# The set-up stage of a two-layer graph network joined to its scatter stage, with three scatter tables for four

### What does this kernel compute?

```python
gathered = edge_weight[:, None] * x[dst]
agg = segment_sum(gathered, src, 3125)
x = layernorm(x + relu(agg @ K + bias))                  # first layer
m = relu(concat([x[src], x[dst], edge_attr]) @ eW1 + eb1) @ eW2 + eb2
agg = segment_sum(m, dst, 3125)
h = x + relu(concat([x, agg]) @ nW1 + nb1) @ nW2 + nb2
x = layernorm(x + layernorm(h))                          # with gamma, beta inside
```

### What was edited?

The block of set-up becomes the head of the scatter stage's block. x is loaded in five transfers into the part of M that is not yet in use, K and x @ K go through the scatter stage's PSUM, and the result lies in `aggd`, from which five stores write it to DRAM. The zeroing of M is divided between VectorE and ScalarE, and only its first five of 25 rows are zeroed at the start; the tables are filled from these, each fill issued behind one of the x @ K copies. The tables are three; scatters 0 to 5 use only two of them. Of the 28 digit batches 8 stay in the head, and 20 are spread over groups k = 2 to 30. The 188 dense tiles lie in steps 8 to 131 (before: 0 to 143), four steps to a group. The weight moves from the wide one-hot to the narrow one, and the wide one is made for four tiles at once. The copies of the transposed M go to ScalarE, the sums of blocks to VectorE, which adds the bias there instead of having it in table 0. The final stage's weights get their space later and are loaded in pieces.

```diff
-TABLES = 4
+TABLES = 3
+GT = 2
...
-    P1 = 36
+    P1 = 33
+    DSTART = 8
+    ZF = 5
+    ZV = 13
+    FILL = 2
+    CONST_STEPS = 11
...
-                    over_blocks(sp, body)
-                    sp.wait_ge(s_zero, 1)
-                    for r in range(TABLES // 2, TABLES):
-                        sp.dma_start(table[r].rearrange("(p n) c -> p n c", p=P),
-                                     zero[:, None, :].broadcast_to([P, TR // P, D])).then_inc(s_tables[r], 16)
-                    sp.wait_ge(s_w, 16)
-                    sp.wait_ge(s_deg, 2)
-                    sp.dma_start(deg_d.rearrange("o (k r) -> (o k) r", r=W), degr[:, :]).then_inc(s_chk, 16)
-                    sp.wait_ge(s_chk, 32)
...
-                    pool.memset(M[:, :, :], 0.0).then_inc(s_m, 1)
...
-                    for b in range(n_tiles // DB):
-                        if b >= 2:
-                            dve.wait_ge(s_cnt, b - 1)
-                        cols = slice(b * DB, (b + 1) * DB)
-                        dve.tensor_tensor(lohot[:, b % 2, :, :], iotab[:, None, 0:W].broadcast_to([P, DB, W]),
-                                          lo[:, cols][:, :, None].broadcast_to([P, DB, W]), ALU.is_equal)
-                        dve.tensor_tensor(hihot[:, b % 2, :, :], iotab[:, None, 0:NK].broadcast_to([P, DB, NK]),
-                                          hi[:, cols][:, :, None].broadcast_to([P, DB, NK]), ALU.is_equal).then_inc(s_digit, 1)
-                    dve.wait_ge(s_cnt, n_tiles // DB)
-                    dve.tensor_copy(degc[:, :], ps_d[0:W, 0:NK]).then_inc(s_deg, 1)
-                    dve.wait_ge(s_cnt, n_tiles // DB + 1)
-                    dve.tensor_copy(degr[:, :], ps_t[0:NK, 0:W]).then_inc(s_deg, 1)
-                    dve.wait_ge(s_m, 1)
...
+        FW = TR // P // FILL * D
+        fill_after = {4: 0, 12: 1, 24: 2}
+        clear_after = {6: 0, 10: 1, 13: 2, 16: 3, 18: 4, 21: 5}
...
-            dense_at.setdefault(t * SUB1 // ND, []).append(t)
+            dense_at.setdefault(DSTART + t * (SUB1 - DSTART) // ND, []).append(t)
...
+        x_order = [*range(1, NI), 0]
+        DB = 14
+        NDB = n_tiles // DB
+        HEAD_DB = 8
+        deg_at = {2 + (b - HEAD_DB) * 3 // 2: b for b in range(HEAD_DB, NDB)}
+        DEG_END = max(deg_at)
+
+
+        table_of = [i % 2 for i in range(6)] + [2 - (i - 6) % 3 if TABLES == 3 else i % TABLES for i in range(6, 4 * NQD)]
+        last_of = [max([z for z in range(i) if table_of[z] == table_of[i]], default=-1) for i in range(4 * NQD)]
...
+                    xt = M[:, ZV:NB, :].rearrange("p h d -> p (h d)")[:, 0:NI * 2 * NPI].rearrange("p (i c n) -> p i c n", c=2, n=NPI)
+
                     @block.sync
                     def _(sp):
-                        sp.dma_start(xkd[:, :, :], xk_d[0:DM, :].rearrange("(k p) c -> p k c", p=P)).then_inc(d_xk, 16)
-                        for k in range(NQD):
+                        xT = a["xT"].rearrange("(c p) n -> p c n", p=P)
+
+                        def load_x(i):
+                            g = x_order[i]
+                            sp.dma_start(xt[:, i, :, :], xT[:, :, g * NPI:(g + 1) * NPI]).then_inc(s_xt[i], 16)
+
+                        sp.dma_start(chk[:, :, :], a["dst_row"].rearrange("o (p g e) -> (o p) g e", g=4, e=P)).then_inc(s_chk, 16)
+                        sp.dma_start(dci[:, :], a["dst_col"]).then_inc(s_dst, 16)
+                        sp.dma_start(kw[:, :, :], a["K"].rearrange("(c p) n -> p c n", p=P)).then_inc(s_kw, 16)
+                        load_x(0)
...
+                        for i in range(1, NI):
+                            load_x(i)
+                        sp.dma_start(w_c[:, :], a["w_col"]).then_inc(s_w, 16)
...
+                        rows(0)
+                        rows(1)
+                        sp.wait_ge(m_tab0, 3)
+                        for g in range(NI):
+                            sp.wait_ge(s_xst[g], 16)
+                        for k in range(NQD):
+                            t = ND + 4 * k
+                            if k >= 2:
+                                rows(k)
...
+                            if k == 1:
+                                sp.dma_start(xkd[:, :, :], xk_d[0:DM, :].rearrange("(k p) c -> p k c", p=P)).then_inc(d_xk, 16)
+                            if k == DEG_END + 5:
+                                sp.wait_ge(s_deg, 2)
+                                sp.dma_start(deg_d.rearrange("o (k r) -> (o k) r", r=W), degr[:, :]).then_inc(s_chk, 16)
+                            if k == NQD - 1:
+                                sp.wait_ge(s_chk, 32)
...
+                        dve.memset(M[:, 0:ZF, :], 0.0).then_inc(s_zero, 1)
...
+                        for b in range(HEAD_DB):
+                            digits(b)
+                        dve.wait_ge(s_w, 16)
...
-                                dve.tensor_tensor(hot[:, r, :, :], iota[:, None, 0:SW].broadcast_to([P, 4, SW]),
-                                                  relP[:, 4 * k:4 * k + 4][:, :, None].broadcast_to([P, 4, SW]), ALU.is_equal)
-                            dve.tensor_scalar(same[:, r, j, :], srow[:, r, j, :], src_c[:, t:t + 1], w_c[:, t:t + 1],
-                                              ALU.is_equal, ALU.mult).then_inc(q_hot, 1)
-                            dve.scalar_tensor_tensor(junk[:, j, :], srow[:, r, j, :], src_c[:, t:t + 1], tri[:, :], ALU.is_equal,
+                                dve.tensor_tensor(one[:, r, :, :], iota[:, None, 0:SW].broadcast_to([P, 4, SW]),
+                                                  relP[:, 4 * k:4 * k + 4][:, :, None].broadcast_to([P, 4, SW]),
+                                                  ALU.is_equal).then_inc(q_one, 1)
+                                dve.tensor_tensor(same[:, r, :, :], srow[:, r, :, :],
+                                                  src_c[:, t:t + 4][:, :, None].broadcast_to([P, 4, P]), ALU.is_equal)
+                                dve.wait_ge(q_one, k + 1)
+                                dve.tensor_tensor(hot[:, r, :, :], one[:, r, :, :],
+                                                  w_c[:, t:t + 4][:, :, None].broadcast_to([P, 4, SW]), ALU.mult).then_inc(q_hot, 1)
+                            dve.scalar_tensor_tensor(junk[:, j, :], srow[:, r, j, :], src_c[:, t + j:t + j + 1], tri[:, :], ALU.is_equal,
...
+                            else:
+                                dve.wait_ge(s_m, NB - ZV + 1)
+                                for r in range(TABLES):
+                                    dve.wait_ge(s_tables[r], 16)
...
+                            if s == 4:
+                                dve.memset(M[:, ZF:ZV, :], 0.0).then_inc(s_m, 1)
+                            if j == 1 and k in deg_at:
+                                digits(deg_at[k])
...
+                        act.wait_ge(s_zero, 1)
+                        zeros = M[:, 0:ZF, :].rearrange("p h c -> p (h c)")[:, 0:FW]
+
+                        def fill(r):
+                            act.dma_start(table[r].rearrange("(p a n) c -> p a (n c)", p=P, a=FILL),
+                                          zeros[:, None, :].broadcast_to([P, FILL, FW])).then_inc(s_tables[r], 16)
+
+                        def cleared(j):
+                            act.copy(M[:, ZV + j, :], M[:, 0, :]).then_inc(s_m, 1)
+
+                        for j in (9, 10, 11):
+                            cleared(j)
+                        for b in range(NB):
+                            act.wait_ge(s_xmm, b + 1)
+                            act.copy(aggd[:, x_order[b // BPI] * BPI + b % BPI, :], ps_m[:, b % 4, 0:D]).then_inc(s_xcp, 1)
+                            if b in fill_after:
+                                fill(fill_after[b])
+                            if b in clear_after:
+                                cleared(clear_after[b])
...
+                        def turned(u):
+                            n = len(blocks[4 * u:4 * u + 4]) * P
+                            act.wait_ge(d_tr, u + 1)
+                            if u >= 3:
+                                act.wait_ge(d_gm, 4 * (u - 2))
+                            act.copy(mt[:, u % 3, 0:n], ps_k[:, u % 2, 0:n]).then_inc(d_mt, 1)
...
+                        def xk_group(i):
+                            pe.wait_ge(s_xt[i], 16)
+                            for z in range(BPI):
+                                b = i * BPI + z
+                                if b >= 4:
+                                    pe.wait_ge(s_xcp, b - 3)
+                                for c in range(2):
+                                    mm = pe.matmul(ps_m[:, b % 4, 0:D], xt[:, i, c, z * P:(z + 1) * P], kw[:, c, :], start=c == 0,
+                                                   stop=c == 1)
+                                mm.then_inc(s_xmm, 1)
...
+                        for i in range(NI):
+                            xk_group(i)
```

(17 more changed lines are left out.)

### What does the profiler show before the change?

One profiled execution on the slowest core, in us unless ns is written; L12 is line 12 of the kernel. 1 busy time (PEld: TensorE's weight loads), 2 busy tenths in 40 slices (PEclk: granted clock), 3 DMA queues, 4 the chain that ended last, 5 costly groups with the idle time before them and its releaser, 6 DMA issues. The chain is left out here.

```text
span 1435.6 us, 20865 instructions
## 1 busy us (share of the span) xinstructions
PE 1173.3 (82%) x4757; PEld 534.2 (37%) x4757; DVE 827.9 (58%) x2329; ACT 610.8 (43%) x1354; POOL 813.2 (57%) x695
## 2 busy tenths in 40 slices
PE   5546767868798928895999999979988888699996
PEld 3443433323366613342222222222233333255554
DVE  7687767868854526544555555635555555323345
ACT  1104554544422202233666666646766776311000
POOL 6104888877887722335777777746766664023222
PEclk9756787877999968997999999989999999899998
DMA  9806888787887758887999999979899999212210
GB/s 323 274 1 125 127 127 124 117 149 118 125 126 112 102 118 273 288 279 221 304 286 273 271 272 267 284 231 268 251 272 261 267 259 239 67 58 68 72 39 31
DMA packets 171855, 268.00 MB, mean 187 GB/s; under 512 B 22844, under 2 KB 107325, under 8 KB 171724
## 3 DMA queue, kind: packets, MB, share of 16 engines
q0 software_dynamic: 62832, 136.02, 43.1%
q1 hardware_dynamic: 102060, 123.62, 30.1%
q10 hardware_dynamic: 6832, 6.95, 1.4%
HBM read 199.97 MB, written 66.52 MB: 186 GB/s over the span
## 5 line engine op out<-in xcount | busy, mean ns | idle before, releaser
L1261 POOL DMA_INDIRECT gat_ma<-A_scratch,sci x392 | 374.5, 955 | 178.8 <-issue 97.5
L1379 PE MATMUL ps_p_ma<-rhs_ma,lhs_ma 128*128 128x512 f32 x784 | 407.2, 629 | 55.7 <-DMA lhs_ma<-in_eaT 34.8
L797 POOL DMA_INDIRECT table_scratch<-msg_q,idx_q x204 | 318.2, 1560 | 145.8 <-ACT msg_q L701 85.0
L1344 ACT ACTIVATE gat_ma<-gat_ma 128x512 f32<-128x512 f32 x392 | 240.7, 622 | 165.3 <-DVE gat_ma L1283 165.2
L1283 DVE TENSOR_TENSOR gat_ma<-ps_p_ma,gat_ma 128x512 f32<-128x512 f32 x392 | 259.0, 680 | 10.2 <-PE ps_p_ma L1379 9.8
L1379 PEld LDWEIGHTS ps_p_ma<-rhs_ma,lhs_ma 128*128 128x128 f32 x784 | 124.2, 191 | 294.2 <-DVE gat_ma L1283 137.7
L732 PE MATMUL ps_k_d<-kr_d,lw_d 128*128 128x250 f32 (+3 forms) x376 | 160.9, 551 | 69.9 <-DVE M L648 35.5
L1301 DVE TENSOR_TENSOR sumT<-ps_t_ma,sumT 128x128 f32 x264 | 75.0, 284 | 134.9 <-PE ps_t_ma L1398 132.2
L732 PEld LDWEIGHTS ps_k_d<-kr_d,lw_d 128*128 128x128 f32 x376 | 76.8, 236 | 136.7 <-issue 90.9
L1390 PE MATMUL ps_a_ma<-gat_ma,hot_ma 128*32 128x512 f32 x784 | 104.6, 606 | 1.9 <-ACT gat_ma L1344 1.9
L680 ACT ACTIVATE sq_d<-iotaK,nlo 128x128 f32<-128x128 f32 x188 | 74.0, 394 | 57.8 <-PEq L322 57.8
(11 more groups left out here) (150 smaller groups left out, 1475.8 us busy)
## 6 DMA issues: line engine op xcount, KB each, us to landing
rhs_ma<-B_scratch SPq DMA_DIRECT2D x132, 128.0 KB, 6.4
srow_q<-in_src_row SPq DMA_DIRECT2D x51, 256.0 KB, 3.9
part<-table_scratch SPq DMA_DIRECT2D x20, 640.0 KB, 6.2
drow_ma<-in_dst_row SPq DMA_DIRECT2D x98, 128.0 KB
lhs_ma<-in_eaT SPq DMA_DIRECT2D x98, 128.0 KB, 6.5
table_scratch<-zero SPq DMA_DIRECT2D x2, 3328.0 KB, 19.8
win_q<-xk_scratch SPq DMA_DIRECT2D x204, 32.0 KB
A_scratch<-ao SPq DMA_DIRECT2D x25, 256.0 KB, 3.6
```

The lines of the kernel that those rows point to most:

```text
L797: pool.indirect_dma_start(table[i % TABLES][:, :], bass.IndirectOffsetOnAxis(ap=idx[:, s:s + 1], axis=0), msg[:, s, :], None, compute_op=A ...
L1261: pool.indirect_dma_start(gat[:, t % NGAT, :], None, A_d[:, :], bass.IndirectOffsetOnAxis(ap=sci[:, t:t + 1], axis=0)).then_inc(m_gat[t % ...
L1344: act.activation(gat[:, t % NGAT, :], gat[:, t % NGAT, :], ACT.Relu).then_inc(m_relu, 1)
L1379: pe.matmul(ps_p[:, t % 4, :], lhs[:, t % (4 * NQ), :], rhs[:, b % 4, :], start=True, stop=True).then_inc(m_prod, 1)
```

### What were the times without the change?

| stretch (us of the span) | what | PE busy | DVE busy | ACT busy | POOL busy | DMA share | GB/s |
|---|---|---|---|---|---|---|---|
| 0 to 123 | set-up, up to the first scatter | 63.53 | 90.58 | 16.04 | 31.17 | 0.58 | 190 |
| 123 to 514 | 204 scatters, dense tiles | 307.20 | 268.97 | 161.82 | 317.83 | 0.81 | 121 |
| 533 to 640 | tables read back, node tensors | 85.81 | 63.67 | 30.82 | 33.77 | 0.82 | 279 |
| 640 to 1340 | messages | 633.72 | 356.56 | 392.37 | 405.67 | 0.82 | 229 |
| 1340 to 1436 | final stage | 83.01 | 46.50 | 9.72 | 24.71 | 0.14 | 45 |

### What happened to the run time?

Faster: a run takes 2.6% less time than it did.

The changed kernel took 1394.07 us (1392.21 to 1400.99 in 4 runs) against 1432.06 us before: a ratio of 0.9743, with a 95% interval of 0.97 to 0.9786. The profiled execution took 1393.28 us, with a span of 1391.5 us, 44.1 us less than the span before. Three rows of the tile views answer to the earlier trace rows and show the next stages; the second and third come from the views of `part` and `ps_ab` (duration ns min/median/max, first and last start).

A forecast was written before the change was run, and what follows sets the result against it. It took GpSimd's scatters to bound the scatter stage, behind a 122.6 us set-up without scatters. From 1432 us, 62 removed, 16 given back and 6 saved in reading gave 1380 us, range 1352 to 1408.

The forecast's parts named there:

- The start, forecast at 60 us: Set-up ahead of the scatter stage: first scatter at 60 us, set by x @ K and its stores landing; 62 us removed.
- The give-back inside the scatter stage: Scatter stage: 16 us given back, 12 us at 0.06 us a scatter and 4 us for first six and busier dense groups.
- The 12 us put down to three tables: Scatter stage: 0.06 us a scatter, 12 us in all, since three tables allow a scatter 5.5 us to land, four 7.4.
- The rival forecast of 1486 us: Scatter stage: landings of 7.3 us make each scatter 2.45 us instead of 1.85, 122 us more; slower was given 0.05.
- The 4 us for the first six scatters and the busier groups: Scatter stage: 4 us more for the first six scatters, with 3.7 us each to land, and the busier dense groups.
- Reading three tables instead of four, counted as 6 us: Stage that reads the tables: 3.3 MB less at 279 GB/s saves at most 12 us, counted as 6.

The follow-up runs named there:

- A second kernel with the same head: The changed kernel with the final stage's weights loaded in one burst at group 49 of the message stage, as before the change; 1393.73 us, ratio 0.9712.

### Why the prediction came out as it did

- **The outcome.** The time was forecast at 1380 us, within 1352 to 1408, and was 1394.07. The main cause of the gain is that a serial set-up was taken off the front of a stage that GpSimd's scatters bound: the first scatter starts at 64.2 us and not at 122.6. With all 28 batches of digit operations (VectorE's comparisons that count the node degrees) kept ahead of the scatters, the start is still at 81.6 us and the kernel takes 1397.08 us. So 41 of the 58 us come from the head's new order and from the joining, not from digits moved into the stage. In the kernel before, with its set-up reordered alone (zeroing on ScalarE, count matmuls ahead of x @ K, digit matmuls between its groups), the start came 15.4 us earlier, the stage stayed at 387.7 us and the time fell from 1432.9 to 1413.85 us. The rest of the 41 us was not divided: the joining and x loaded ahead of the table fills were not run alone.
- **The start, forecast at 60 us, with 62 us removed: right.** It was 64.2 us, 58.4 removed. That x @ K and the landing of its stores would set it was right as well: VectorE was ready at 38.9 us, while the last store was issued at 40.9 and the window loads that wait for it at 56.5.
- **The give-back inside the scatter stage, counted as 16 us: this is the step that failed.** The stage is still bound by GpSimd, which most often starts a scatter every 1.85 us, as was said, but it grew by 34.1 us. The 16 us were put together from 12 for three tables and 4 for the first six scatters and the busier groups; the first has the wrong mechanism and the second the wrong size. What lengthened the stage is mostly VectorE's work beside the scatters: 12.9 us went when 20 of the 28 digit batches were left out.
- **The 12 us put down to three tables: wrong.** It was reckoned that scatters would wait for landings with three tables. They did wait more, 18.7 us in the stage against 3.5 before, but behind the first six scatters, which use only two tables, the waits set nothing. There a fourth table brought them from 12.0 to 4.1 us, and that part of the stage took 400.8 us with it and 400.1 without. The whole stage was 427.2 us against 423.8, and the kernel took 1413.69 us. The rival forecast of 1486 us, in which every scatter pays for landings of 7.3 us, fell with it.
- **The 4 us for the first six scatters and the busier groups: far too small.** The first six alone lost 12.4 us. Of this 7.6 us went when VectorE's zeroing of 5.18 us was moved ahead of the first scatter (one scatter had taken 7.56 us beside it and then took 1.59); the stage became 5.7 us shorter. A second kernel with the same head lost 8.3 us in its first six scatters and not 12.4, so the zeroing costs 3.5 to 7.6 us there, by where it falls. The digits among the dense tiles cost more: with 20 of 28 batches left out, the stage was 12.9 us shorter and the kernel took 1378.76 us; with them put back into the head the stage was 17.4 us shorter, and the start 17.4 us later. The two times, 1394.07 and 1397.08 us, can't be told apart.
- **How VectorE costs GpSimd time.** There are two ways. The scatter instruction itself is held: beside VectorE's digit operation it takes 2.35 us, beside its zeroing 7.56, and otherwise 1.54. And the messages that it scatters come late. Between scatters 6 and 131 the 20 batches cost 14.5 us, 7.3 by longer instructions and 7.1 by waits for messages. Scatters 72 to 131 took 134.4 us after the change and 117.6 before, with VectorE busy 86% and 80% of them; without the 20 batches they took 123.9 us. The Trainium skill, "SBUF — State Buffer", in the section "SBUF: two separate sides", says that an exclusive lock on a pair of ports lets a VectorE instruction in a 2-port mode keep GpSimd from writing the descriptors of its DMAs. The zeroing held the scatter as such a lock would: 7.56 us fell to 1.59 when the memset was not beside it. Whether the memset runs in a 2-port mode no run here shows. For the digits' two-input operation the trace shows that the two coincide, and the run without the 20 batches that the longer instructions mostly go with them (from 12.1 us above the usual to 4.8).
- **Reading three tables instead of four, counted as 6 us: undersized.** The stage lost 10.5 us, and with the fourth table back it was 12.3 us longer, close to the upper bound of 12 us worked out from 3.3 MB at 279 GB/s. The other kernels with three tables took 127.9 to 131.9 us there.
- **Not forecast: 9.3 us less in the message stage** (the second layer's pass over all edges). The burst of weight loads is ruled out, as that stage took 551.6 us with the burst put back. The kernel before with its set-up reordered, whose message stage is unchanged, took 552.2 us there against 558.9, and the kernel with all digits in the head 557.5 against 549.6. So the same code varies by 7 to 8 us without a cause that was found, and no part of the 9.3 us could be shown to belong to the change.
- **Luck in the number.** The time came out 14 us above the forecast because errors of both signs met. The start missed by 4 us and the stage grew 18 us more than was counted; against this stand 4.5 us more from the reading and 9.3 us in the message stage that nobody forecast. The profiled spans differ by 44.1 us and the medians by 38.0, which is the remaining 6 us. Without the 9.3 us the sum of the steps would lie near 1403 us, still in the range.
- **Left open.** With the 20 batches out the stage is still 21.2 us longer than before: 9.4 us in the first six scatters (20.7 us against 11.3), 3.9 in the next 66, 6.3 in scatters 72 to 131 and 1.6 in the rest. A comparison that is now made for four tiles at once also holds scatters (one of 2.00 us beside it), and the dense tiles now lie in 124 steps where they had 144, which would load VectorE and TensorE more there; neither was changed alone. The delay of the last store by the third fill, issued 0.7 us ahead of it, was read from the timeline and not tried.

### What carries over to other kernels?

Find the serial chain ahead of a bounded stage, and take out of it what waits for nothing that it needs: here two small matmuls, which needed nothing of x @ K, stood behind all of it, and VectorE waited 20 us for them. Moving work from the front into the stage pays only if the engine that takes it has room and doesn't disturb the engine that bounds the stage: with 20 digit batches moved, 17.4 us gained ahead were 17.4 us lost within. A buffer that is read back has a price of its own; the fourth table bought no pace in the scatters and cost 12 us of reading.

### What did the runs show of the hardware?

- A GpSimd indirect DMA instruction of 1.54 us took 7.56 us with a VectorE memset of 128x6144 float32 (5.18 us) beside it, and 5.80 us in the kernel with all digits in the head, where the memset had begun 0.93 us ahead of it. In both it ended 1.55 us after the memset did, that is, its whole usual time later. In the first case the scatter had begun 0.83 us ahead of the memset and was held all the same, while the memset kept its 5.18 us. In the three other kernels with a memset of 5.18 us beside a scatter, the scatter took 6.19, 6.21 and 6.93 us and again ended 1.54 to 1.55 us after it. With a bf16 `tensor_tensor` of 128x896 beside it, it took up to 2.5 us.
- The second of these cases, in the timeline of that kernel:

```profile
85.16 5.18 DVE L624 MEMSET M<- 128x6144 f32 x1 [1.23 <-issue]
86.09 5.80 POOL L825 DMA_INDIRECT table_scratch<-msg_q,idx_q  x1 [0.74 <-DMA table_scratch<-msg_q,idx_q]
```

- In the kernel before, the other way round, VectorE's three small casts beside GpSimd's 16.09 us memset lasted 16.2 to 16.3 us each; in the changed kernel a cast of the same 128x64 elements took 0.19 us.
- A store of 640 rows issued 0.7 us behind a 3.3 MB table fill on another engine's queue landed after 14.5 us, and the fill after 15.6; the loads that waited for the store were issued 15.6 us behind it. What the store takes without the fill was not measured.
